# A decoder on eight cores: wide attentions attended quad by quad, output rows reordered by the loads, and a new order of work

## The chip, the cores and the metric

The kernel runs on the eight cores of one Trainium2 chip. Each core computes two of the sixteen samples by itself; nothing is exchanged between cores. The metric is the device time of the slowest core in microseconds (us). The engines are TensorE (PE), VectorE (DVE), ScalarE (ACT), GpSimd (POOL) and SyncE (SP), which issues loads and stores.

## The reference

Every sample is 128 rows of 256 columns in float32. Three blocks follow one another, each with a residual:

```python
x = x + attn(layernorm(x), WQ, WK, WV, WO)             # 16 heads of 16, causal
x = x + xattn(layernorm(x), ctx, ctx, W_q, b_q, ...)   # 16 heads of 16, keys and values from ctx
x = x + ffn(layernorm(x))                              # two layers, below

# attn, xattn
scores = einsum('bhqd,bhkd->bhqk', Q, K) / sqrt(16)    # attn: masked above the diagonal
attn   = einsum('bhqk,bhkd->bhqd', softmax(scores), V)
out    = heads side by side @ W_o.T + b_o              # attn: WO, no bias

# one layer of ffn, twice (8 heads of 64)
h = shift_token(x)             # the right half of the columns comes from the row before
q, k, v = split(h @ wqkv)
q, k = rotary_xpos(l2norm(q) * qs, l2norm(k) * ksc)
x = x + local_attention(q, k, v) @ wo
h = layernorm(shift_token(x)) * lg + lb
a, g = split(h @ w1 + b1)      # 682 columns each
x = x + (a * gelu(g)) @ w2 + b2
```

With 128 rows the local attention has one window, so it is causal over the sample.

## The kernel before, in words

A core has two samples, 0 and 1. Each has four phases of attention: SELF and CROSS ("wide", sixteen heads of 16 columns, context length 128), LOCAL0 and LOCAL1 (eight heads of 64); an MLP follows each local one. Each sample has four PSUM banks, B[0] to B[3], which serve everything in turn.

What every engine does and in which order is written out by hand in one string, `ORDER`: a list of steps with the sample ahead. Each engine goes through the whole list (`follow`) and issues those steps for which it has a function, in that order; semaphores count what is ready. So a step that waits holds up all later steps of its engine, of both samples.

A wide attention of one sample runs as follows. The rows are normalised ("statistics", "deviations" on GpSimd, which raises the variance to the power -1/2, "normalise"), transposed ("transpose rows", "read rows"), and projected to queries, keys and values. Keys and values are laid out twice with zeroes (`own_2`, `spread_values`), so that a pair of heads (e = 0, 1) shares 32 rows. The scores of 16 heads fill the four banks, four heads ("a quad", bank i) each: `wide_scores`, row strip i of the array for quad i, with heads (t, e) in it. Per quad there follow: "maximum" (VectorE, L893), "exponentials" (ScalarE, L1054, four instructions with the row sums), "transposes" (TensorE, L696, back into the quad's bank), "read transposes" (VectorE, L912), "row sums" (a reciprocal, L906) and "spread shares" (GpSimd, L1126). When all four quads are there, "transpose shares" (L705), "read shares" (ScalarE, L1071) and "attend" (L717) follow: 16 matmuls into bank 1, quad i on column strip i, both transposed halves t. Then "read outputs" (L919) scales all 256 columns, "output projection" (L744) multiplies two halves of 128 rows with `wo_self` or `wo_cross` into bank 0, and "add" (L938) adds the residual. In the cross attention the residual with the output bias, `XB`, is made by GpSimd; the bias itself takes in b_v through the output weights: "spread bias" (L925, VectorE, waits for `ld_cross`), "output bias" (TensorE) and "add output bias".

A local attention works in two groups of four heads: "project heads", "squares" (ScalarE), "sums" (VectorE, L943, L946), "norms" (GpSimd, L1169, eight columns to the power -1/2), "rotate" (VectorE, one product of 512 columns, L953, and two of 256, L959), "add heads" (VectorE, 512 columns, L964), "normalise keys" (L971), "transpose heads", "read heads", then mask, scores, maximum, exponentials, transposes, shares, attend, output projection in two halves.

The loads are all issued by SyncE in one order; `ident`, `own` and `mask` by ScalarE. SyncE waits once: the last rows of w_2 are written onto rows that "pad" (GpSimd) has cleared, and w_qkv[1], wo_loc[1], w_1[1] and w_2[1] stand behind that.

The twelve matmuls at the start multiply zeroes ("warming").

## Time and profile before

| | |
|---|---|
| median of three runs | 149.39 us (148.55 to 150.16) |
| profiled execution | 148.38 us |
| its span, slowest core (core 5) | 146.8 us (all cores 145.9 to 146.8) |
| TensorE busy (matmuls) | 131.4 us, 89% |
| VectorE, ScalarE, GpSimd busy | 93.1, 77.4, 38.7 us |
| HBM read | 11.92 MB |
| granted TensorE clock, mean by core | 0.998 to 1.000 |

The span runs from the first to the last instruction of a core; the execution's time lies 1.6 us above it. Busy time of TensorE counts each matmul with its modelled end, so a busy stretch is not one at the peak. Lines as L717 are lines of the kernel before.

### The profile page before, as it was taken

The numbers are of one execution on the slowest core, as the hardware profiler recorded it, in microseconds if no ns is written. First come the engines' busy times: TensorE is split into PE (matmuls) and PEld (weight loads), VectorE is DVE, ScalarE is ACT, GpSimd is POOL, SyncE is SP. The second block draws the span as 40 slices with busy tenths as digits, with TensorE's granted clock in tenths as the row PEclk, the third lists the DMA queues.
The fourth block names the chain that finished last, engine by engine and source line by source line (L and its number), as shares of the span: only waits on it lengthen the run. The fifth ranks groups of instructions, "written<-read, shape, count | busy, mean of one in ns | idle before, by whom it ended". The sixth has DMA issues, their size and how long they took to land.

```text
span 146.8 us, 3455 instructions; the slowest of 8 cores (145.9 to 146.8 us)
## 1 busy us (share of the span) xinstructions
PE 131.4 (89%) x980; PEld 102.5 (70%) x980; DVE 93.1 (63%) x248; ACT 77.4 (53%) x291; POOL 38.7 (26%) x77
## 2 busy tenths in 40 slices
PE   5998889999687699699998899999999998899992
PEld 4575756866475487484775798999685676699991
DVE  0333678796888659978855555339769864655332
ACT  3112899723948821458787422332488978521430
POOL 6110012120157304606602030007305702450000
PEclk9999999999999999999999999999999999999999
DMA  3798899999994000000000000000000000000002
GB/s 68 154 316 225 231 297 225 294 290 369 339 307 154 4 0 0 4 0 0 0 4 0 2 0 0 4 0 0 2 4 0 0 2 0 4 0 0 0 4 71
DMA packets 6721, 12.40 MB, mean 84 GB/s; under 512 B 1756, under 2 KB 5552, under 8 KB 6192
## 3 DMA queue, kind: packets, MB, share of 16 engines
q1 hardware_dynamic: 6272, 12.06, 27.2%
q10 hardware_dynamic: 432, 0.13, 0.5%
q8 instruction: 9, 0.15, 0.4%
q14 instruction: 8, 0.07, 0.2%
HBM read 11.92 MB, written 0.26 MB: 83 GB/s over the span
## 4 chain that ended last, share of the span: by engine, by line
PE 59%; ACT 12%; DVE 10%; issue 9%; DMA 4%; POOL 3%; SPq 1%; DVEq 1%; ACTq 0%; POOLq 0%
PE pair L792 13%; PE pair L752 10%; ACT probs L1054 9%; PE pair L801 7%; PE pair L744 5%; DMA X<-in_x 4%; PE pair L696 3%; PE pair L717 3%; PE pair L684 3%; PE pair L728 2%; PE pair L672 2%; PE pair L582 2%; PE pair L705 2%; PE pair L767 2%; POOL rn L1169 2%
## 5 line engine op out<-in xcount | busy, mean ns | idle before, releaser
L1054 ACT ACTIVATE probs<-pair,negmax 128x128 f32<-128x128 f32 x64 | 22.6, 395 | 6.2 <-DVE negmax L893 6.2
L752 PE MATMUL pair<-w_qkv,xL 128*128 128x256 f32 (+1 forms) x80 | 23.0, 426 | 0.1
L792 PEld LDWEIGHTS pair<-hT,w 128*128 128x128 f32 (+1 forms) x176 | 21.9, 190 | 0.7
L792 PE MATMUL pair<-hT,w 128*128 128x128 f32 (+1 forms) x176 | 22.4, 275 | 0.0
L1169 POOL TENSOR_TENSOR rn<-ss,minus_half 128x8 f32<-128x8 f32 x8 | 14.2, 1772 | 29.0 <-DVE ss L946 29.0
L1092 ACT ACTIVATE gate<-pair,b 128x128 f32<-128x128 f32 (+1 forms) x24 | 8.7, 367 | 21.4 <-PE pair L792 21.4
L752 PEld LDWEIGHTS pair<-w_qkv,xL 128*128 128x128 f32 x80 | 14.3, 190 | 4.0 <-issue 2.6
L696 PE MATMUL pair<-ident,probs 128*128 128x128 f32 x96 | 14.4, 278 | 2.5 <-ACT probs L1054 2.4
L1126 POOL COPY share<-rec 128x64 f32<-128x64 f32 (+1 forms) x24 | 7.5, 321 | 29.9 <-DVE rec L906 29.9
L1054 ACT ACTIVATE probs<-pair,negmax,rn 128x128 f32<-128x128 f32 x32 | 14.3, 463 | 1.6 <-DVE negmax L900 1.6
L1054 ACT ACTIVATION_READ_ACCUMULATOR probs<-pair,negmax 128x1 f32 x64 | 15.0, 235 | 0.0
L696 PEld LDWEIGHTS pair<-ident,probs 128*128 128x128 f32 x96 | 10.6, 140 | 6.1 <-issue 5.5
L1115 POOL TENSOR_TENSOR rstd<-vare,minus_half 128x1 f32<-128x1 f32 x10 | 5.5, 547 | 30.7 <-DVE vare L840 30.7
L988 DVE SCALAR_TENSOR_TENSOR heads_T<-pair,b,gate 128x128 f32<-128x128 f32 x20 | 6.9, 348 | 10.1 <-ACT gate L1092 9.9
L893 DVE TENSOR_REDUCE negmax<-pair 128x4 f32<-128x512 f32 x16 | 10.4, 684 | 4.3 <-PE pair L672 4.3
L801 PE MATMUL pair<-w,heads_T 128*128 128x256 f32 x40 | 11.7, 385 | 0.0
L912 DVE COPY pT<-pair 128x512 f32<-128x512 f32 x16 | 10.6, 677 | 0.3 <-issue 0.3
L1075 ACT ACTIVATE sq<-pair 128x512 f32<-128x512 f32 x8 | 4.8, 604 | 9.8 <-PE pair L752 9.8
L744 PE MATMUL pair<-wo_loc,oT 128*128 128x256 f32 x32 | 7.9, 389 | 0.0
L943 DVE TENSOR_REDUCE ss<-sq 128x8 f32<-128x512 f32 x8 | 5.5, 682 | 3.0 <-ACT sq L1075 3.0
L801 PEld LDWEIGHTS pair<-w,heads_T 128*128 128x128 f32 x40 | 6.5, 191 | 0.5
L1054 ACT ACTIVATION_READ_ACCUMULATOR probs<-pair,negmax,rn 128x1 f32 x32 | 6.7, 209 | 0.0
(110 smaller groups left out, 230.2 us busy)
## 6 DMA issues: line engine op xcount, KB each, us to landing
w_qkv<-in_w_qkv SPq DMA_DIRECT2D x2, 1536.0 KB, 14.0
w<-in_w SPq DMA_DIRECT2D x2, 1386.0 KB, 13.7
w<-in_w SPq DMA_DIRECT2D x2, 640.0 KB
wo_loc<-in_wo_loc SPq DMA_DIRECT2D x2, 512.0 KB, 13.2
w_self<-in_w_self SPq DMA_DIRECT2D x3, 256.0 KB, 6.3
w_cross<-in_w_cross SPq DMA_DIRECT2D x1, 768.0 KB, 7.1
X<-in_x SPq DMA_DIRECT2D x2, 128.0 KB, 4.6
C<-in_ctx SPq DMA_DIRECT2D x2, 128.0 KB, 6.2
```

Of the source, the lines that this page charges most:

```text
L696: last = pe.transpose(to, m.probs[j][:, h, :], ident[:])
L744: last = pe.matmul(m.B[PROJ_BANK[phase]][:, 0:D], m.oT[:, t, :], w[:, t, :], start=t == 0, stop=t == tiles - 1)
L752: last = pe.matmul(bank[:, at:at + width], m.xL[:, k, :], w_qkv[l][:, k, col:col + width], start=k == 0, stop=k == KT - 1)
L792: last = pe.matmul(bank[0:n, at:at + P], w_1[l][:, k, col:col + n], m.hT[:, k, :], start=k == 0, stop=k == KT - 1)
L801: last = pe.matmul(m.B[2][:, 0:D], m.hid[f], w_2[l][:, f, :], start=f == 0, stop=f == FT - 1)
L893: dve.tensor_reduce(m.negmax[j][:], m.B[j].rearrange("p (h c) -> p h c", h=QUAD), AX.X, ALU.max, negate=True).then_inc(m.s_negmax_ready, 1)
L912: dve.tensor_copy(m.pT[j][:].rearrange("p h c -> p (h c)"), m.B[j]).then_inc(m.s_pT_ready[j], 1)
L988: dve.scalar_tensor_tensor(m.hid[f][0:nf, :], bank[0:nf, 0:P], b_1[0:nf, l, 0, f:f + 1], m.gate[f % 3][0:nf, :], ALU.add, ALU.mult).then_i ...
L1054: last = act.activation(m.probs[j][:, h, :], block, ACT.Exp, scale=scale, bias=m.negmax[j][:, h:h + 1], accum_out=m.rsum[j][:, h:h + 1])
L1092: act.activation(m.gate[f % 3][0:nf, :], bank[rows, at:at + P], ACT.Gelu, bias=b_1[rows, l, 1, f:f + 1]).then_inc(m.s_gate_ready, 1)
L1126: pool.tensor_copy(to, rec).then_inc(m.s_spread, 1)
L1169: pool.tensor_tensor(m.rn[:, g].rearrange("p w h -> p (w h)"), m.ss[:, g].rearrange("p w h -> p (w h)"), minus_half[:], ALU.pow).then_inc( ...
```

## The change

It has six parts.

1. **Attend by quad.** "attend i" takes one quad: its four heads (t, e) go to four column strips of one output bank, and two quads (b = 0, 1) add up in it, values being shifted by 16 columns with zeroes on the other side. Quads 0 and 1 give the first half of the output rows (bank 0), quads 2 and 3 the second (bank 1). Shares, their transposes, scales, outputs and the projection go by these halves of 128. The last quad's transposes go in two pieces, the first two heads into bank 1 as soon as their exponentials are there ("transposes 3", read by VectorE), the last two into bank 3 ("last transposes", read by ScalarE). The row sums of a half are inverted and spread in one instruction each: two reciprocals instead of four.
2. **Row order.** The output rows now come out in another order, so the rows of `wo_self`, `wo_cross` and the value bias (`b_rows`) are loaded in that order, each by eight loads of 16 partitions. `w_qkv[0]` goes ahead of them, `b_o` behind. "spread bias" waits for all 17 loads of `ld_cross_out`.
3. **Residual by matmul.** The cross attention's residual is a matmul of `XB` with the identity into bank 2, onto which the projection accumulates; the statistics and the normalisation of the local stage read the bank, and "add" only copies it.
4. **Local attention.** Rotation by two products of 512 columns, the sine factors being laid out by head in `rots_sin`; the sum of the keys stays on VectorE, that of the queries goes to GpSimd ("add queries"); the power of eight columns becomes "key norms" and "query norms", four each.
5. **Moved steps.** Reading the context (both samples) and sample 1's self queries go from ScalarE to VectorE; keys are projected ahead of queries; "pad" stands in LOCAL0 instead of SELF; the cross queries are projected into two banks; the exponential and gelu tables are loaded at other places; the first hidden layer waits for its two input halves one by one.
6. **A new `ORDER`** throughout.

The core of the diff: of `ORDER` the new lines around the end of sample 0's self attention, then the loads, then the added lines of the functions (what they replace stands in the listing above):

```diff
+0: transpose shares 0 0, transposes 0 3, read transposes 0 2, read shares 0 0, last transposes 0
+0: read transposes 0 3, attend 0 0, row sums 0 1, read last transposes 0
+1: maximum 0 1
+0: attend 0 1
+0: spread shares 0 1, attend 0 2, attend 0 3, read outputs 0 0
+1: maximum 0 2
+0: transpose shares 0 1, context value projection
+1: maximum 0 3
+0: read shares 0 1
+1: exponentials 0 1
+0: read outputs 0 1, output projection 0 0, output projection 0 1, spread bias
+1: transposes 0 0, exponentials 0 2
+0: add 0, context key projection
+1: row sums 0 0
+0: statistics 1
+1: spread shares 0 0, transposes 0 1
...
             sp.dma_start(b_cols[:], a["b_cols"]).then_inc(ld_cross, 16)
-            sp.dma_start(wo_self[:], a["wo_self"]).then_inc(ld_self_out, 16)
-            sp.dma_start(wo_cross[:], a["wo_cross"]).then_inc(ld_cross_out, 16)
+            sp.dma_start(w_qkv[0][:], a["w_qkv"][0]).then_inc(ld_qkv[0], 16)
+            for at, t, b, e in output_rows():
+                sp.dma_start(wo_self[at:at + QK_DIM], by_chunk(a["wo_self"])[b, e, :, :, t, :]).then_inc(ld_self_out, 16)
+            for at, t, b, e in output_rows():
+                sp.dma_start(wo_cross[at:at + QK_DIM], by_chunk(a["wo_cross"])[b, e, :, :, t, :]).then_inc(ld_cross_out, 16)
+            for at, t, b, e in output_rows():
+                sp.dma_start(b_rows[at:at + QK_DIM], by_chunk(a["b_cols"])[b, e, :, :, 2, :]).then_inc(ld_cross_out, 16)
             sp.dma_start(b_o[:], a["b_o"].broadcast_to([P, D])).then_inc(ld_cross_out, 16)
-            sp.dma_start(w_qkv[0][:], a["w_qkv"][0]).then_inc(ld_qkv[0], 16)
...
             def transpose_probs(m, phase, j):
+                pe.wait_ge(m.s_probs_ready, PIECES_BEFORE[phase] + j + 1)
+                if phase >= LOCAL0:
+                    for h in range(QUAD):
+                        u = h % PAIRS
+                        last = pe.transpose(m.pair[j][:, h // PAIRS, u * P:(u + 1) * P], m.probs[j][:, h, :], ident[:])
+                elif j < QUAD - 1:
+                    for h in range(QUAD):
+                        last = pe.transpose(m.B[j][:, h * P:(h + 1) * P], m.probs[j][:, h, :], ident[:])
+                else:
+                    pe.wait_ge(m.s_pT_ready[FIRST_BANK], phase + 1)
+                    for h in range(2):
+                        last = pe.transpose(m.B[FIRST_BANK][:, h * P:(h + 1) * P], m.probs[j][:, h, :], ident[:])
+                last.then_inc(m.s_pT_bank, 1)
+            def transpose_last(m, phase):
+                pe.wait_ge(m.s_probs_ready, PIECES_BEFORE[phase] + PIECES)
+                for h in range(2):
+                    last = pe.transpose(m.B[QUAD - 1][:, h * P:(h + 1) * P], m.probs[QUAD - 1][:, 2 + h, :], ident[:])
+                last.then_inc(m.s_pT_bank, 1)
+            def transpose_shares(m, phase, g):
+                pe.wait_ge(m.s_spread, 2 * phase + g + 1)
+                if phase <= CROSS:
+                    if g == 0:
+                        pe.wait_ge(m.s_pT_ready[0], phase + 1)
                     else:
+                        pe.wait_ge(m.s_oT_ready, 2 * phase + 1)
+                    pe.transpose(m.B[0][:, 0:P], m.share[:, g * P:(g + 1) * P], ident[:]).then_inc(m.s_scale_bank, 1)
+                    return
                 pe.wait_ge(m.s_pT_ready[g], phase + 1)
                 for u in range(PAIRS):
+                    last = pe.transpose(m.B[SCALE_BANK[phase][g]][:, u * P:(u + 1) * P],
+                                        m.share[:, g * HALF + u * P:g * HALF + (u + 1) * P], ident[:])
                 last.then_inc(m.s_scale_bank, 1)
 
+            def attend_wide(phase, m, i):
 
                 values = m.V if phase == SELF else m.Vc
+                c, b = i // 2, i % 2
+                pe.wait_ge(m.s_pT_ready[i], phase + 1)
+                if i == 0:
+                    pe.wait_ge(m.s_scale_ready, 2 * phase + 1)
+                if i >= 2:
+                    pe.wait_ge(m.s_pT_first, phase + 1)
                 for t in range(KT):
                     for e in range(2):
+                        s, at = 2 * t + e, t * P + i * PAIR + (e - b) * QK_DIM
+                        last = pe.matmul(m.B[OUT_BANK[phase][c]][s * PAIR:(s + 1) * PAIR, 0:P], values[:, e, at:at + PAIR],
+                                         m.pT[i][:, s, :], start=b == 0, stop=b == 1)
+                if b == 1:
+                    last.then_inc(m.s_av_bank, 1)
...
+            def project_out(m, phase, g):
+                w, loaded, loads, tiles = ((wo_self, ld_self_out, PLACES, KT), (wo_cross, ld_cross_out, 2 * PLACES + 1, KT),
                                            (wo_loc[0], ld_loc_out[0], 1, IT), (wo_loc[1], ld_loc_out[1], 1, IT))[phase]
                 pe.wait_ge(loaded, 16 * loads)
+                pe.wait_ge(m.s_oT_ready, 2 * phase + g + 1)
+                if phase == SELF:
+                    pe.wait_ge(m.s_scale_ready, 2)
+                for t in range(tiles // 2 * g, tiles // 2 * (g + 1)):
+                    last = pe.matmul(m.B[PROJ_BANK[phase]][:, 0:D], m.oT[:, t, :], w[:, t, :],
+                                     start=t == 0 and phase != CROSS, stop=t == tiles - 1)
+                if g == 1:
                     last.then_inc(m.s_proj_bank, 1)
+            def residual(m):
+                pe.wait_ge(m.s_xb_ready, 1)
+                pe.wait_ge(m.s_pT_ready[PROJ_BANK[CROSS]], CROSS + 1)
+                pe.matmul(m.B[PROJ_BANK[CROSS]][:, 0:D], ident[:], m.XB[:], start=True, stop=False)
...
+                elif n == LN_CROSS:
+                    dve.wait_ge(m.s_added, ADD_SELF)
+                elif n == LN_LOCAL:
+                    dve.wait_ge(m.s_proj_bank, CROSS + 1)
                 else:
...
+            def reciprocals(m, phase, g):
+                quads = (2, QUAD + 1)[g] if phase <= CROSS else g + 1
+                dve.wait_ge(m.s_probs_ready, PIECES_BEFORE[phase] + quads)
+                dve.reciprocal(group_heads(m.rec, phase, g), group_heads(m.rsum, phase, g)).then_inc(m.s_rec_ready, 1)
 
             def read_pT(m, phase, j):
                 if not pT_on_vector(phase, j):
                     return
+                dve.wait_ge(m.s_pT_bank, PIECES_BEFORE[phase] + j + 1)
+                heads, bank, read = (QUAD, j, m.s_pT_ready[j]) if j < QUAD - 1 else (2, FIRST_BANK, m.s_pT_first)
+                dve.tensor_copy(m.pT[j][:, 0:heads].rearrange("p h c -> p (h c)"), m.B[bank][:, 0:heads * P]).then_inc(read, 1)
+            def read_outputs(m, phase, g):
+                at, n = (g * P, P) if phase <= CROSS else (g * HALF, HALF)
+                dve.wait_ge(m.s_scale_ready, 2 * phase + g + 1)
+                dve.wait_ge(m.s_av_bank, 2 * phase + g + 1)
+                dve.tensor_tensor(m.oT[:].rearrange("p t c -> p (t c)")[:, at:at + n], m.B[OUT_BANK[phase][g]][:, 0:n],
+                                  m.scale[:, at:at + n], ALU.mult).then_inc(m.s_oT_ready, 1)
 
             def spread_bias():
 
-                dve.wait_ge(ld_cross, 32)
+                dve.wait_ge(ld_cross_out, 16 * (2 * PLACES + 1))
+                for t in range(KT):
+                    half = slice(t * P // 2, (t + 1) * P // 2)
+                    dve.tensor_copy(b_v[half], b_rows[half, :, t:t + 1].broadcast_to([P // 2, KT, P])).then_inc(prepared, 1)
...
                 if phase == CROSS:
-                    dve.wait_ge(m.s_xb_ready, 1)
+                    dve.tensor_copy(m.X[:], m.B[PROJ_BANK[CROSS]][:, 0:D]).then_inc(m.s_added, 1)
+                    return
+                to, rows = ((m.X, m.X), None, (m.Y, m.Y), (m.Y, m.Y))[phase]
...
+                                  rots[l][:].unsqueeze(2).broadcast_to([P, 2, QUAD, DH]), ALU.mult).then_inc(m.s_rotated, 1)
+                swapped = x.rearrange("p (h a c) -> p h a c", h=2 * QUAD, a=2)[:, :, ::-1, :]
+                dve.tensor_tensor(m.rb[g].rearrange("p (h a c) -> p h a c", h=2 * QUAD, a=2), swapped,
+                                  rots_sin[l][:].rearrange("p w h (a c) -> p (w h) a c", a=2), ALU.mult).then_inc(m.s_rotated, 1)
 
             def sum_heads(m, l, g):
+                dve.wait_ge(m.s_rotated, 2 * (GROUPS * l + g + 1))
+                dve.tensor_tensor(m.ra[g][:, HALF:], m.ra[g][:, HALF:], m.rb[g][:, HALF:], ALU.add).then_inc(m.s_summed, 1)
...
+            def read_last(m, phase):
+                act.wait_ge(m.s_pT_bank, PIECES_BEFORE[phase] + PIECES)
+                act.copy(m.pT[QUAD - 1][:, 2:QUAD].rearrange("p h c -> p (h c)"),
+                         m.B[QUAD - 1][:, 0:2 * P]).then_inc(m.s_pT_ready[QUAD - 1], 1)
...
+            def norms(m, w, l, g):
+                pool.wait_ge(m.s_sumsq, sums_done(m, l, g))
+                pool.tensor_tensor(m.rn[:, g, w], m.ss[:, g, w], minus_half[:, 0:QUAD], ALU.pow).then_inc(
+                    (m.s_rq_ready, m.s_rk_ready)[w], 1)
+            def add_queries(m, l, g):
+                pool.wait_ge(m.s_rotated, 2 * (GROUPS * l + g + 1))
+                pool.tensor_tensor(m.ra[g][:, 0:HALF], m.ra[g][:, 0:HALF], m.rb[g][:, 0:HALF], ALU.add).then_inc(m.s_q_ready, 1)
...
+def output_rows():
+    for t in range(KT):
+        for e in range(2):
+            for b in range(2):
+                yield t * HALF // 4 + e * PAIR + b * QK_DIM, t, b, e
+def by_chunk(ap):
+    return ap.rearrange("(c b e d) k n -> b e d c k n", c=KT, b=2, e=2)
```

## Rows read from the trace of the kernel before

**Rows 1.** The page's part 1: busy time by engine, share of the span, instructions.

```profile
PE 131.4 (89%) x980; PEld 102.5 (70%) x980; DVE 93.1 (63%) x248; ACT 77.4 (53%) x291; POOL 38.7 (26%) x77
```

**Rows 2.** Busy time in four stretches: length; engines in the page's order; clock, DMA.

```profile
7.57:51.41 43.84, 37.45 (x346) 28.18 (x347) 31.83 (x83) 28.11 (x148) 10.18 (x36) 1.00 0.82 254
51.41:83.82 32.41, 29.65 (x213) 21.56 (x214) 23.87 (x62) 18.38 (x55) 10.19 (x12) 1.00 0.01 1
83.82:103.27 19.45, 19.45 (x136) 17.86 (x134) 10.55 (x29) 5.93 (x16) 3.90 (x4) 1.00 0.00 1
103.27:128.37 25.10, 23.64 (x160) 16.68 (x160) 18.06 (x47) 18.66 (x56) 9.33 (x10) 1.00 0.01 2
```

**Rows 3.** ScalarE's timeline, 30 to 36 us: start, length; in brackets the idle before.

```profile
30.68 0.37 ACT L1016 COPY xT<-pair 128x256 f32<-128x256 f32 x1 [2.02 <-PE pair L575]
...
35.52 0.37 ACT L1054 ACTIVATE probs<-pair,negmax 128x128 f32<-128x128 f32 x1 [3.76 <-DVE negmax L893]
```

**Rows 4.** The chain that ended last, in order of time: start, length, what.

```profile
23.11 1.13 PE pair L582 x8
24.30 1.08 PE pair L717 x32
...
26.08 1.11 PE pair L744 x4
27.29 0.43 DVE X L938
...
51.41 1.96 PE pair L752 x8
...
53.59 1.01 PE pair L717 x32
```

**Rows 5.** Groups by form: copies out of a bank; busy, mean ns of one.

```profile
L912 DVE COPY pT<-pair 128x512 f32<-128x512 f32 x16 | 10.6, 677 | 0.3 <-issue 0.3
...
L1071 ACT COPY scale<-pair 128x256 f32<-128x256 f32 x12 | 4.5, 375 | 3.9 <-PE pair L705 3.9
```

**Rows 6.** SyncE's timeline: start and length of the issue of loads.

```profile
1.06 0.39 SPq L518 DMA_DIRECT2D X<-in_x  x1
...
5.95 0.43 SPq L526 DMA_DIRECT2D b_cols<-in_b_cols  x1
...
9.01 0.76 SPq L530 DMA_DIRECT2D w_qkv<-in_w_qkv  x1
...
11.03 1.17 SPq L534 DMA_DIRECT2D qks<-in_k_scale  x1
...
24.08 0.44 SPq L547 DMA_DIRECT2D w<-in_w  x1
```

**Rows 7.** DMA issues by line: KB each, median us from issue to landing.

```profile
w_qkv<-in_w_qkv SPq DMA_DIRECT2D x2, 1536.0 KB, 14.0
...
X<-in_x SPq DMA_DIRECT2D x2, 128.0 KB, 4.6
...
out<-Y SPq DMA_DIRECT2D x2, 128.0 KB, 1.8
```

**Rows 8.** VectorE's timeline: rotation and sum of sample 0's first head group.

```profile
55.49 0.68 DVE L953 TENSOR_TENSOR wide<-pair,rots 128x512 f32<-128x512 f32 x1
56.08 0.74 DVE L959 TENSOR_TENSOR wide<-pair,rots 128x256 f32<-128x256 f32 x2
56.93 0.69 DVE L964 TENSOR_TENSOR wide<-wide 128x512 f32<-128x512 f32 x1
```

**Rows 9.** Groups by form: the two powers on GpSimd; busy, mean ns of one.

```profile
L1169 POOL TENSOR_TENSOR rn<-ss,minus_half 128x8 f32<-128x8 f32 x8 | 14.2, 1772 | 29.0 <-DVE ss L946 29.0
...
L1115 POOL TENSOR_TENSOR rstd<-vare,minus_half 128x1 f32<-128x1 f32 x10 | 5.5, 547 | 30.7 <-DVE vare L840 30.7
```

**Rows 10.** GpSimd's timeline: the same sum of 256 columns twice.

```profile
87.43 0.73 POOL L1148 TENSOR_TENSOR XB<-Y,b 128x256 f32<-128x256 f32 x1
...
101.75 1.02 POOL L1148 TENSOR_TENSOR XB<-Y,b 128x256 f32<-128x256 f32 x1
```

650 lines of the change are left out of this document (326 added, 324 removed).

## The prediction

> **What bounds the kernel now.** I read the busy shares first. TensorE is busy 89% of the span [rows 1]. A busy share is an average over stages, so next I cut the span where the kernel changes its work [rows 2]; the granted clock stands at the full level, 2.4 GHz, in all four stretches, so no term below is a clock term. Three kinds of stage come out. From 7.57 to 51.41 both samples are in the two wide attentions; TensorE shows 6.4 us without any matmul (43.84 less 37.45). In the first local attention (51.41 to 83.82) it shows 2.8 us, in the second (103.27 to 128.37) 1.5 us. Between them, in the first MLP, it shows none: 19.45 of 19.45. The MLPs are bound by matmuls and nothing in this change makes them shorter. What can be gained is in the attentions, where one sample has to wait for a chain through four engines and the other has nothing ready.
>
> The waits say the same from the side. ScalarE is the busiest helper of a wide attention, sixteen exponentials per sample and phase, yet it stands idle 2.02 us before 30.68 and 3.76 us before 35.52 [rows 3]: all exponentials of the self attention are done and those of the cross attention cannot start. So in that stretch the chain from the last exponential of sample 0 to its next scores sets the time. I then read that chain piece by piece [rows 4]: behind the last transposes stands a context projection (1.13), then one attend of all sixteen heads (1.08) that waits for all four quads, the output scaling, the projection (1.11), and the sum at 27.29.
>
> **The wide attentions, step by step.** The sum is against the profiled execution: 148.38 us, of which 146.8 are its span; the median of three runs is 149.39.
>
> TensorE's work is the same but for one thing: the residual of the cross attention becomes a matmul of 256 columns with the identity. It costs what a quarter of the four-record projection costs twice over, some 0.45 us per sample (half of the 0.86 to 1.11 of a projection), inside the schedule below. The attends were on four column strips before too: 32 records in 1.01 to 1.08 us. The packing saves nothing; what changes is that a quad can be attended once it is read, so that only the last one is left when the exponentials end.
>
> I place the new order by hand with durations of the trace. Reading the context (both samples) and the queries of sample 1 leave ScalarE, about 0.4 us each; sample 0's self exponentials then end 0.6 sooner, at 20.8. The last quad's transposes are read half by VectorE and half by ScalarE, 256 columns each (about 0.38, against 0.68 for 512 [rows 5]). Attend 2 and 3 follow at about 21.8 and 22.1. The second shares go over GpSimd, TensorE and ScalarE, and stand behind a quad of sample 1's exponentials on ScalarE (1.4), so their copy ends at 23.4; second outputs 23.75; second projection half ends 24.4; sum at 24.6, against 27.29 [rows 4]. By the same steps sample 0's cross exponentials start at 33.9 instead of 35.5 [rows 3], sample 1's self sum comes at about 31.7, and sample 0's last cross exponential at about 40. Its local statistics read the projection bank itself. **Sample 0's first head projection then starts at 49.3, against 51.41: 2.1 us less.** By that time sample 1's wide attention is done too. Before, its share transposes (0.2), attend (1.01) and projection (1.11 in [rows 4], 0.9 when it follows directly) stood between sample 0's heads: **another 2.1 us less** of TensorE work in the next stage.
>
> The price of more pieces: sixteen attends become pieces of four matmuls. The bound below is nothing, as pieces fall into TensorE's idle time; above, each of some twelve added pieces costs what 32 records need beyond their columns, at most 0.2 us, 2.4 us. I take **0.3 more**, near the low end, since the wide stage has 6.4 us of cover; if that cover is gone it is the upper bound. The Trainium skill (TensorEngine Tiling (Array Packing), Key Properties) says that changing the tiling mode drains TensorE. The sum goes by the row above, and by the rule it would be the upper bound, 2.4 instead of 0.3.
>
> **The loads, and the new wait.** The output weights come in 16-row pieces: eight loads for wo_self, eight for wo_cross and eight for b_rows, in place of two loads, all in SyncE's one queue and behind w_qkv[0]. In front of the pieces SyncE reaches w_qkv[0] at about 6.4 (where it issues wo_self now) and leaves it at 7.2. b_o stands behind all 24. What an issue costs: the smallest is 0.43; the first twelve take 0.66 each (1.06 to 9.01); the first 26 take 0.89 (1.06 to 24.08); the eleven from 11.03 to 24.08 take 1.19 each, the queue being full [rows 6]. From issue to landing a transfer takes 1.8 us in a quiet queue and 4.6 at the start [rows 7]; I take 3.1 from the start of b_o's issue. So b_o lands at 7.2 + 24 x 0.43 + 1.8 = 19.3 at the least, 26.1 at 0.66, 31.7 at 0.89, 38.9 at 1.19.
>
> Who waits: "spread bias" on VectorE waited for two early loads before and now waits for all seventeen of ld_cross_out, b_o among them. VectorE reaches it at about 24.3, with "add 0" of sample 0, its statistics, and every copy of sample 1's transposes queued behind it. TensorE and ScalarE run dry behind that. The delay is 0 at the least, 1.8 at 0.66, 7.4 at 0.89, 14.6 at 1.19. The pieces are small (32 KB, 16 partitions), which speaks for the quick end; but a load of qks, 32 KB as well, took 1.17 in the full queue [rows 6]. I take 3 us, of which the exponentials of sample 1 that go on hide a fifth: **2.4 us more**.
>
> wo_self itself must be there at 23.5: w_qkv[0] lands at 23.0 now (9.01 + 14.0 [rows 7]) with 0.64 MB in front that is now behind it, so about 20.5, and wo_self 1 us later. Nothing. The pad of w_2 on GpSimd moves from 22 to about 70, and SyncE holds everything from the last piece of w_2[0] on until then. First needed of these are w_2[0] at about 79 and w_qkv[1] at about 90; alone in the queue they have 10 us and more. Nothing, unless a load takes the 14 us it took in a full queue. The factors of the rotation take wider instructions on GpSimd (about 4 us in one go); the first shares of sample 0's cross attention stand behind them until about 38.7, and ScalarE wants them at 40.
>
> **The local attentions.** Per group VectorE has two rotation products instead of three (the two halves take 0.74, a full-width one 0.59 until the next begins), and adds keys only, half of a sum that takes 0.6 [rows 8]; GpSimd raises four key norms by themselves: 0.55 us for one column and 1.77 for eight [rows 9], so about 1.05 for four, 0.7 sooner. The chain from squares to normalised keys is 1.1 us shorter. It is last for one group per sample and stage at most; and sample 1 is 5 us behind sample 0 instead of 10, which brings its key work under sample 0's matmuls. Against it the queries are added on GpSimd, 0.73 us, before the heads can be transposed. TensorE's visible idle time in both stages is 4.3 us [rows 2], and by so much a stage can gain; nothing is the other end. I take **2.5 us less**.
>
> The Trainium skill (SBUF — State Buffer, SBUF: two separate sides) says that a VectorE operation with two SBUF inputs and a GpSimd operation that reads SBUF exclude each other for the whole instruction. The trace agrees as far as it goes: the same GpSimd sum took 0.73 alone and 1.02 beside VectorE's two-SBUF sums [rows 10].
>
> Sum: 148.4 - 2.1 - 2.1 - 2.5 + 0.3 + 2.4 = **144.4 us**.
>
> **The rivals.** *No wait at the bias* (0.27): b_o lands before 24.3, which asks for at most 0.58 us per issue; b_cols took 0.43, the average of no stretch is as low. Then 144.4 - 2.4 = 142.0.
>
> *The wait eats everything and more* (0.09), the slower case: pieces are issued at the full queue's 1.19 us each, b_o lands at 38.9, 14.6 us late, four fifths of it on the path: 148.4 - 6.4 + 11.7 = 153.7. It is slower than before from a delay of 8 us on. Against it: w_qkv[0] has landed by 20.5, the queue behind it is nearly empty, and issues should come down to 0.5 or 0.6 from there.
>
> *The local stages lose* (0.11): GpSimd's sums of the queries hold up the transposes of the heads, and collide with the sum of the keys, which the new order sets beside them. Price: 0.4 (0.73 for 0.35) and 0.3 (1.02 for 0.73) per group, four groups on the path: 2.8 more in place of 2.5 less, 149.7.
>
> *It does nothing* (0.05): the MLPs wait for TensorE alone, and time won ahead of them is lost again because both samples come to them at once: 148.4. For it: the windows of the MLP are already full; against it: work that begins sooner there ends sooner.
>
> The forecast itself, with a wait of 0.5 to 6 us at the bias, has 0.48. Its own range is 142.5 to 147.
>
> **How the numbers follow.** A measurement of this kernel tells 1% from nothing at best: runs spread from 148.55 to 150.16. Low end: no wait at the bias, and all of the 4.3 us in the local stages less a little: 140.5. High end: a delay of 7.4 us instead of 3 gives 147.9, and the local rival 149.7; I stop at 149. Faster by over 1% is below 147.9: all of the forecast and the quick rival, and a little of the others, 0.78. Within 1%: most of the local rival and the one in which nothing happens, 0.13. Slower: the long wait, 0.09.
>
> **What the profile after would show.** Right: VectorE's sum of sample 0 at 25 to 28, behind an idle stretch at the copy of b_rows whose releaser is a DMA; SyncE issuing b_o between 20 and 28; cross exponentials of sample 0 from about 34 plus the delay; head projections of sample 0 at 49 to 52 with no share transposes, attends or projections of sample 1 behind them; MLP windows full as before; key norms of about 1.05 us. Wrong: a wait of TensorE for wo_self or w_2; first heads later than 52; a local stage that is not shorter than 30 us although sample 1's wide work has left it; GpSimd's query sums near 1 us and heads' transposes waiting for them.

## The result, and the profile after

The changed kernel takes 144.94 us (median of four runs, 144.87 to 145.2), the kernel before beside it 149.18 (148.55 to 150.16): a ratio of 0.9713, 95% interval 0.9657 to 0.977. The forecast was 144.4. The total came out, but not by the sum that led to it: two of its terms, -2.1 and +2.4, measured zero and had opposite signs. That the total is near is in good part luck.

The profiled execution has spans of 142.0 to 142.9 us, all clocks at 1.000. First the busy shares [rows 1] of core 5, the slowest in both kernels.

```profile
PE 131.2 (92%) x984; PEld 102.7 (72%) x984; DVE 90.9 (64%) x240; ACT 79.2 (55%) x297; POOL 46.1 (32%) x85
```

TensorE does the same work in 4 us less. To see where, I cut the span at marks that both kernels have: the first products of a stage on TensorE. The four stretches are the wide attentions, the first local stage, the first layers up to sample 0's next heads, and the second local stage (columns as in [rows 2]).

```profile
7.57:51.36 43.79, 40.07 (x388) 29.77 (x388) 33.61 (x84) 28.82 (x154) 10.36 (x26) 1.00 0.55 156
51.36:79.44 28.08, 26.91 (x175) 19.54 (x174) 20.92 (x54) 18.09 (x54) 14.81 (x21) 1.00 0.24 65
79.44:90.28 10.84, 10.84 (x88) 10.51 (x86) 4.87 (x16) 3.04 (x11) 1.28 (x2) 1.00 0.75 227
90.28:124.25 33.97, 31.99 (x209) 23.97 (x207) 22.28 (x56) 21.41 (x62) 14.63 (x19) 1.00 0.01 1
```

The last two are cut otherwise than in [rows 2], where the mark at 103.27 lies 7 us behind sample 0's next heads. The kernel before, cut at the same marks:

```profile
83.82:96.32 12.50, 12.50 (x97) 11.68 (x96) 6.07 (x19) 3.63 (x11) 1.25 (x2) 1.00 0.01 1
96.32:128.37 32.05, 30.59 (x199) 22.86 (x198) 22.54 (x58) 20.95 (x61) 11.98 (x12) 1.00 0.01 2
```

By core 5's TensorE timeline, both kernels:

| from, to | before | after | difference |
|---|---|---|---|
| start to sample 0's self projection | 26.08 | 24.38 | -1.70 |
| to sample 0's first heads | 25.33 | 26.98 | +1.65 |
| first local stage, to its first layer | 32.41 | 28.08 | -4.33 |
| to sample 0's next heads | 12.50 | 10.84 | -1.66 |
| second local stage, to its first layer | 32.05 | 33.97 | +1.92 |
| to the end | 18.43 | 18.65 | +0.2 |

Each stretch from the first heads on repeats within 0.1 us on all eight cores of either kernel, the last one up to its last product (15.78 before, 15.73 after). That makes them a finer measure than the median: below I give them as "wide" (the second line), "local 0", "middle" and "local 1". **All of the gain lies in the first local stage.** The heads start where they did.

The middle and local 1 have to be read together. TensorE's busy time falls by 1.66 us in the one and rises by 1.40 in the other, because ten matmuls of sample 1's MLP (eight of the first layer, two of the second) now stand behind sample 0's next heads. So most of the +1.92 is moved work; idle time in local 1 grows by 0.5, from 1.46 to 1.98. In the first local stage 38 matmuls are gone, which are just sample 1's last share transposes, attends and projection (2, 32 and 4): busy time falls by 2.7 us, idle time by 1.6 (2.76 to 1.17). And sample 1's first heads start 5.39 us behind sample 0's, against 10.5 to 10.6 before, on every core: the 5 instead of 10 that the prediction named.

The predicted wait at the bias first: SyncE's issues [rows 6], then VectorE's copy of b_rows and sample 0's sum (27.29 in [rows 4]), core 5.

```profile
6.09 0.54 SPq L565 DMA_DIRECT2D w_qkv<-in_w_qkv  x1
6.68 4.53 SPq L567 DMA_DIRECT2D wo_self<-in_wo_self  x8
11.26 3.85 SPq L569 DMA_DIRECT2D wo_cross<-in_wo_cross  x8
15.14 4.00 SPq L571 DMA_DIRECT2D b_rows<-in_b_cols  x8
19.19 0.43 SPq L572 DMA_DIRECT2D b_o<-in_b_o  x1
```

```profile
24.26 0.60 DVE L1023 COPY b_v<-b_rows 64x256 f32<-64x256 f32 x2
25.51 0.42 DVE L1037 TENSOR_TENSOR X<-pair,X 128x256 f32<-128x256 f32 x1 [0.65 <-PE pair L815]
```

24 pieces take 12.5 us, 0.52 each. b_o lands 4.6 us after its issue, at 23.7, which is 0.5 us before the copy is due, and the copy stands with no idle time before it. Of the eight cores only core 7 shows a wait that moves anything: 1.19 us, of which 0.7 is in its wide stretch.

Next, why the heads did not start at 49.3: ScalarE's, VectorE's and TensorE's rows between the first cross exponential (35.52 in [rows 3]) and the first heads.

```profile
34.97 0.37 ACT L1158 ACTIVATE probs<-pair,negmax 128x128 f32<-128x128 f32 x1 [3.81 <-DVE negmax L987]
...
42.63 0.50 ACT L1166 COPY pT<-pair 128x256 f32<-128x256 f32 x1
...
44.26 0.43 ACT L1179 COPY scale<-pair 128x128 f32<-128x128 f32 x1
...
47.16 0.49 ACT L1179 COPY scale<-pair 128x128 f32<-128x128 f32 x1
```

```profile
46.41 0.43 DVE L916 BATCH_NORM_STATS2 bn<-pair 128x6 f32<-128x256 f32 x1
```

```profile
48.94 0.66 PE L785 MATMUL pair<-pT,Vc 128*32 128x128 f32 x16 [0.31 <-DVE pT L1008]
49.59 0.30 PE L765 MATMUL pair<-ident,share 128*128 128x128 f32 x1
49.73 0.40 PE L617 MATMUL pair<-ident,C 128*128 128x128 f32 x2
...
51.36 0.81 PE L830 MATMUL pair<-w_qkv,xL 128*128 128x256 f32 x3
```

From 34.97 to 47.4 ScalarE shows no idle time at all: 32 exponentials, one about every 0.34 us, and the copies. Sample 0's two last small copies stand behind a quad of sample 1 each (42.63 and 44.26, its last exponential having ended at 41.1), so its statistics come at 46.41, and its rows are transposed behind sample 1's attends. Two things had been left out of the hand placement: that ScalarE fills up in this stretch, and that TensorE serves sample 1 in between.

The two new kinds of GpSimd work, by form: four norms in 1042 ns (estimate 1.05), the query sums in 735 (estimate 0.73).

```profile
L1284 POOL TENSOR_TENSOR rn<-ss,minus_half 128x4 f32<-128x4 f32 x16 | 16.6, 1042 | 13.8 <-DVE ss L1048 13.8
L1289 POOL TENSOR_TENSOR wide<-wide 128x256 f32<-128x256 f32 x8 | 5.9, 735 | 9.6 <-DVE wide L1058 9.5
```

### The profile page after: what moved, and what is told of

The parts are those of the page before. It is cut to its first block, busy times and chain, and to the rows that moved or that the text cites. A ratio compares the mean times of both kernels' runs of the same rounds, so it can differ in the third digit from the quotient of the medians.

```text
span 142.9 us, 3557 instructions; the slowest of 8 cores (142.0 to 142.9 us)
## 1 busy us (share of the span) xinstructions
PE 131.2 (92%) x984; PEld 102.7 (72%) x984; DVE 90.9 (64%) x240; ACT 79.2 (55%) x297; POOL 46.1 (32%) x85
## 4 chain that ended last, share of the span: by engine, by line
PE 69%; DVE 7%; ACT 5%; issue 5%; DMA 5%; POOL 4%; SPq 2%; DVEq 0%; ACTq 0%; POOLq 0%
PE pair L871 14%; PE pair L830 12%; PE pair L880 7%; PE pair L815 6%; DMA w_self<-in_w_self 5%; ACT probs L1158 4%; PE pair L744 3%; POOL rots_sin L1277 2%; PE pair L732 2%; PE pair L845 2%; PE pair L631 2%; PE pair L797 2%; PE pair L785 2%; PE pair L624 2%; PE pair L741 2%
## 5 line engine op out<-in xcount | busy, mean ns | idle before, releaser
L1284 POOL TENSOR_TENSOR rn<-ss,minus_half 128x4 f32<-128x4 f32 x16 | 16.6, 1042 | 13.8 <-DVE ss L1048 13.8
L1158 ACT ACTIVATION_READ_ACCUMULATOR probs<-pair,negmax 128x1 f32 x64 | 17.2, 277 | 0.0
L1239 POOL COPY share<-rec 128x128 f32<-128x128 f32 (+1 forms) x16 | 5.5, 344 | 30.9 <-DVE rec L1001 30.9
L1087 DVE SCALAR_TENSOR_TENSOR heads_T<-pair,b,gate 128x128 f32<-128x128 f32 x20 | 6.9, 349 | 10.6 <-ACT gate L1208 10.6
L987 DVE TENSOR_REDUCE negmax<-pair 128x4 f32<-128x512 f32 x16 | 10.5, 680 | 2.2 <-PE pair L720 2.0
L880 PE MATMUL pair<-w,heads_T 128*128 128x256 f32 x40 | 10.8, 380 | 0.0
L1008 DVE COPY pT<-pair 128x512 f32<-128x512 f32 (+1 forms) x16 | 9.3, 610 | 0.6 <-PE pair L748 0.3
L1289 POOL TENSOR_TENSOR wide<-wide 128x256 f32<-128x256 f32 x8 | 5.9, 735 | 9.6 <-DVE wide L1058 9.5
L1055 DVE TENSOR_TENSOR wide<-pair,rots 128x512 f32<-128x512 f32 x8 | 5.5, 686 | 4.6 <-ACT sq L1191 4.5
L1179 ACT COPY scale<-pair 128x128 f32<-128x128 f32 (+1 forms) x16 | 5.7, 359 | 4.6 <-PE pair L765 2.7
L1199 ACT COPY heads_T<-pair 128x512 f32<-128x512 f32 x8 | 4.7, 586 | 6.5 <-PE pair L845 6.5
L1015 DVE TENSOR_TENSOR oT<-pair,scale 128x128 f32<-128x128 f32 (+1 forms) x16 | 5.7, 353 | 3.7 <-ACT scale L1179 3.2
## 6 DMA issues: line engine op xcount, KB each, us to landing
w_qkv<-in_w_qkv SPq DMA_DIRECT2D x2, 1536.0 KB, 10.5
```

The costliest lines, as they stand in the source:

```text
L880: last = pe.matmul(m.B[2][:, 0:D], m.hid[f], w_2[l][:, f, :], start=f == 0, stop=f == FT - 1)
L987: dve.tensor_reduce(m.negmax[j][:], m.B[j].rearrange("p (h c) -> p h c", h=QUAD), AX.X, ALU.max, negate=True).then_inc(m.s_negmax_ready, 1)
L1008: dve.tensor_copy(m.pT[j][:, 0:heads].rearrange("p h c -> p (h c)"), m.B[bank][:, 0:heads * P]).then_inc(read, 1)
L1015: dve.tensor_tensor(m.oT[:].rearrange("p t c -> p (t c)")[:, at:at + n], m.B[OUT_BANK[phase][g]][:, 0:n], m.scale[:, at:at + n], ALU.mult) ...
L1087: dve.scalar_tensor_tensor(m.hid[f][0:nf, :], bank[0:nf, 0:P], b_1[0:nf, l, 0, f:f + 1], m.gate[f % 3][0:nf, :], ALU.add, ALU.mult).then_i ...
L1158: last = act.activation(m.probs[j][:, h, :], block, ACT.Exp, scale=scale, bias=m.negmax[j][:, h:h + 1], accum_out=m.rsum[:, at:at + 1])
```

## Experiments

Three groups of four kernels ran, each group on one chip. Unless said otherwise a kernel is the changed one with the edit shown, and computes the same.

**The wide part alone.**

```diff
-0: project heads 0 0
-1: statistics 2, add 1, deviations 2
-0: project heads 0 1, squares 0 0
+0: pad, project heads 0 0, squares 0 0, sums 0 0, project heads 0 1, key norms 0 0, query norms 0 0, rotate 0 0, squares 0 1, add queries 0 0
+0: add keys 0 0, project values 0
+1: add 1
...
```

> The changed kernel up to sample 1's second half of the cross projection; from there the steps of the old order (local attentions and MLPs), with the new instructions of the local stage. Theory A (the traces: both samples' wide work is done at 51.4 and was done at 57.4 before, and the first local stage is 2.2 us shorter by its order and operations, the second not at all): this kernel keeps the 2 us of the wide part and loses most of the 2.2, about 146.5 to 147.5. Rival B (the wide part is all of the gain, the rest of the order is neutral): 144.5 to 145.3. Rival C (the local order is what pays): 148.5 and more.

**The local part alone.**

```diff
-OUT_BANK = ((0, 1), (0, 1), (0, 1), (0, 1))
-PROJ_BANK = (0, 2, 2, 2)
+OUT_BANK = (1, 1, (0, 1), (0, 1))
+PROJ_BANK = (0, 0, 2, 2)
...
```

> The wide attentions, their loads and the order up to sample 1's cross residual as before; behind it the new local operations in the new order. Theory A: 2.2 us under the kernel before, about 147. Rival B: no gain, 149.2. Rival C: nearly all of the gain, 145 to 146.

Measured: 151.72 us (ratio 1.0131, 1.004 to 1.0222) and 151.08 (1.0122, 1.0051 to 1.0193). Each half alone is slower than the kernel before, by a little over 1%. Of the six theories only the first kernel's C has the number, and its reason, that the local order pays, is refuted by the second kernel. Part of both losses is the clock: with the wide part alone the two cores that kept it and hardly waited at the bias (3 and 7) have spans of 146.0 and 146.3, level with the 145.9 to 146.8 before, and with the local part alone the two that kept it (0 and 6) have 147.8 and 147.6. On cores at full clock the stretches are (wide, local 0, middle, local 1): 27.0, 31.5, 12.5, 32.1 for the wide part alone and 25.3, 32.7, 10.8, 34.1 for the local part alone, against 27.0, 28.1, 10.8, 34.0 with both. So local 0 (32.4 before) is 0.9 shorter by the first, no shorter by the second, and 4.3 shorter by the two together. Two stretches of the first local stage show the reason: first the wide part alone (core 3), then the local part alone (core 0), then both (core 3) (length, PE busy, PEld, DVE, ACT, POOL, clock, DMA).

```profile
56.00:60.00 4.00, 1.38 (x6) 0.42 (x4) 3.58 (x11) 1.17 (x2) 3.18 (x5) 1.00 0.99 275
60.00:64.00 4.00, 3.87 (x26) 3.28 (x27) 2.96 (x6) 1.00 (x4) 2.19 (x3) 1.00 0.92 292
```

```profile
56.00:60.00 4.00, 3.25 (x12) 1.76 (x10) 2.52 (x7) 0.60 (x1) 2.67 (x4) 1.00 0.00 0
60.00:64.00 4.00, 2.70 (x15) 2.27 (x16) 3.07 (x7) 1.15 (x4) 1.79 (x2) 1.00 0.02 4
```

```profile
56.00:60.00 4.00, 4.00 (x23) 3.43 (x21) 3.89 (x9) 1.66 (x3) 3.41 (x4) 1.00 0.00 0
60.00:64.00 4.00, 4.00 (x29) 2.31 (x26) 3.61 (x10) 2.96 (x11) 2.69 (x3) 1.00 0.00 0
```

What TensorE waits for, two rows of the first kernel and two of the second:

```profile
58.39 0.63 PE L831 MATMUL pair<-ident,wide 128*128 128x128 f32 x4 [1.64 <-POOL wide L1275]
...
60.05 0.38 PE L681 MATMUL pair<-mask,ident 128*128 128x256 bf16 x2 [1.03 <-ACT heads_T L1185]
```

```profile
60.58 0.41 PE L583 MATMUL pair<-ident,C 128*128 128x128 f32 x2 [1.33 <-DVE C L871]
...
61.71 1.97 PE L760 MATMUL pair<-w_qkv,xL 128*128 128x256 f32 x8 [0.72 <-ACT xL L1027]
```

In the old order TensorE is idle for 2.6 of 4 us while sample 0's first group is made ready (its filler, sample 1's wide work, is gone). What it waits for last there is not the keys but GpSimd's query sum, which this kernel sets behind both powers and which takes 0.96 us at that place; so the size of that hole is in part this mixture's own. (The DMA share of 0.99 is loads that this kernel starts earlier, as its "pad" stands at the head of the stage; neither row waits for them.) In the new order it is idle for 2.0 us when sample 1 comes late, as sample 1's rows and heads are that order's filler. With both there is no hole. The distance between the two samples' first heads says the same: 5.39 us with both, but 10.0 and 10.2 with one half alone, on cores at full clock. The rest of the loss, on other cores, is the clock (below).

**Loads, and the query sum.** The output weights unreordered (so its outputs mix up the heads), and one sum of 512 columns on VectorE.

```diff
-            for at, t, b, e in output_rows():
-                sp.dma_start(wo_self[at:at + QK_DIM], by_chunk(a["wo_self"])[b, e, :, :, t, :]).then_inc(ld_self_out, 16)
+            sp.dma_start(wo_self[:], a["wo_self"]).then_inc(ld_self_out, 16)
...
```

> The changed kernel with the output weights, the value bias rows and b_o loaded by four whole loads ahead of w_qkv[0], as before; the rows are then not reordered, so the outputs of the two wide attentions meet the wrong weight rows. Theory A (the traced wait at the bias copy is nothing, b_o is issued at 19.2): no difference, 144.7 to 145.2. Rival D (24 small loads disturb the early loads of keys, context and w_cross although none is waited for by name): 143.5 to 144.3.

```diff
-                dve.tensor_tensor(m.ra[g][:, HALF:], m.ra[g][:, HALF:], m.rb[g][:, HALF:], ALU.add).then_inc(m.s_summed, 1)
+                dve.tensor_tensor(m.ra[g], m.ra[g], m.rb[g], ALU.add).then_inc(m.s_summed, 1)
```

> The changed kernel with queries and keys added in one VectorE instruction of 512 columns, nothing added on GpSimd. Prediction's step (keys alone are ready 0.26 us sooner, queries come from GpSimd in 0.73 us beside it): 0.3 to 1 us slower than the changed kernel, 145.2 to 146. Rival E (GpSimd's sum delays key norms and blocks VectorE's sums of two operands): 0.3 to 1 us faster.

Measured: 144.64 us (0.972, 0.9643 to 0.9797): theory A, the pieces cost nothing that the median shows. And 147.05 (0.9853, 0.9782 to 0.9924): local 0 took 28.77 on every core, local 1 34.23 or, on cores 0 and 6, 35.55. The sum on GpSimd is worth 0.7 and 0.3 us, so the prediction's step holds in the stages; the total lies above its range, with the clock on those two cores and waits of up to 1.5 us at the bias on top.

**The changed kernel again, the wait, and the norms.**

> The changed kernel itself, unaltered, as the reference for the three runs that share its chip. Both theories: 0.971 of the kernel before, 144.5 to 145.5 us, all clocks at or near 1.000; first head projection of sample 0 at 50.6 to 51.4, first layers at 78.7 to 79.5 and 123.5 to 124.4. If it comes out 1 us or more away from that, the differences of under 1 us between kernels on other chips say nothing.

Measured: 145.35 us (0.9746, 0.9681 to 0.9811); local 0, middle and local 1 as in the first execution of the changed kernel within 0.05. Core 7 waited 1.60 us for b_o.

```diff
-            sp.dma_start(b_o[:], a["b_o"].broadcast_to([P, D])).then_inc(ld_cross_out, 16)
...
                 sp.dma_start(b_2[:, l, :], a["b2"][l:l + 1, :].broadcast_to([P, D])).then_inc(ld_mlp, 16)
+            sp.dma_start(b_o[:], a["b_o"].broadcast_to([P, D])).then_inc(ld_cross_out, 16)
```

> The changed kernel with the one load of b_o issued seven small loads later, behind the biases of the MLP, so that it is issued at about 27.4 and lands at about 32, where the copy of b_rows on VectorE is due at 24.3. This puts in the wait of 7 us that the prediction feared and that did not come. Theory A (the prediction's own pass-through of four fifths): 5.6 to 6 us more, 150.5 to 151. Theory B (the wait stands in front of sample 0's self sum, and everything of both samples comes behind it, so it passes whole, and the gap of TensorE costs clock on top): 7 to 9 more, 152 to 154. Theory C (the idle time that ScalarE has before its cross exponentials, 3.8 us, takes up half of it): 3 to 4 more, 148 to 149.

Measured: 160.05 us (1.0748, 1.0669 to 1.0827). The wait was 15.7 us on the slowest core, over twice what was planned: b_o, issued at 28.11, landed 11.7 us later, not 4.6.

```profile
28.11 0.43 SPq L583 DMA_DIRECT2D b_o<-in_b_o  x1
```

```profile
39.89 0.61 DVE L1023 COPY b_v<-b_rows 64x256 f32<-64x256 f32 x2 [15.68 <-DMA b_o<-in_b_o]
```

That core's span is 158.7, 16.0 above the 142.7 that it has in the changed kernel, the clock of 0.50 around the end of the gap (36 to 44 us) included. So the loss is as long as the wait, and theory B has the mechanism; all three mis-sized the landing. How much of the 16.0 is the clock was not separated, but short waits on cores at full clock can be read by themselves: 2.46 us in the early table below made the wide stretch 1.94 longer (28.94), 2.96 in the wide part alone 2.43 (29.43, core 1). Only the first 0.5 us is free. It is idle time that VectorE has between the copy and sample 0's sum in any case (0.65 before 25.51), and what is beyond it passes whole.

```diff
-                pool.tensor_tensor(m.rn[:, g, w], m.ss[:, g, w], minus_half[:, 0:QUAD], ALU.pow).then_inc(
+                pool.tensor_tensor(m.rn[:, g].rearrange("p w h -> p (w h)"), m.ss[:, g].rearrange("p w h -> p (w h)"), minus_half[:], ALU.pow).then_inc(
...
```

> In the changed kernel GpSimd raises eight columns to the power -1/2 in one instruction, at the place of the key norms, for queries and keys, as the kernel before did; the query norms' own instruction is gone. One instruction took 1.77 there, two take 1.04 each. Theory A (the keys' chain is last in each group and the split is what made the local stages shorter): 0.7 us later per group on the path, one to four groups: 0.7 to 2.8 more, 145.6 to 147.7. Theory B (the keys' norms are hidden under TensorE's work of the other sample): nothing, 144.5 to 145.4, or 0.3 less, as GpSimd has 0.3 less work per group.

Measured: 149.22 us (1.0015, 0.9981 to 1.0049): undoing this one part takes back the whole gain. Local 0 is 29.54 (+1.45), local 1 35.17 on cores 4, 6 and 7 (+1.2) and 36.51 on the five others. Theory A, its upper end, and the clock. Two stretches of local 1 on core 0 and then on core 4:

```profile
110.00:114.00 4.00, 2.39 (x9) 0.87 (x7) 3.17 (x9) 3.03 (x11) 2.69 (x3) 1.00 0.00 0
114.00:118.00 4.00, 3.51 (x22) 2.40 (x24) 3.03 (x7) 1.45 (x3) 2.66 (x3) 0.60 0.00 0
```

```profile
110.00:114.00 4.00, 2.42 (x9) 0.90 (x7) 3.17 (x9) 3.05 (x11) 2.67 (x3) 1.00 0.00 0
114.00:118.00 4.00, 3.48 (x34) 2.45 (x36) 3.67 (x8) 1.53 (x4) 3.07 (x4) 1.00 0.00 0
```

**Heads first.** Sample 0's copies and heads ahead of sample 1's last quads.

```diff
 0: row sums 1 1, last transposes 1, read transposes 1 2, spread shares 1 1, attend 1 0, attend 1 1
-0: read transposes 1 3
-1: maximum 1 2
-0: residual, read last transposes 1
-1: exponentials 1 1, transposes 1 0
+0: read outputs 1 0, read transposes 1 3, residual, transpose shares 1 1, read last transposes 1, read shares 1 1
+0: attend 1 2, attend 1 3
+1: maximum 1 2, exponentials 1 1, transposes 1 0
...
```

> Only the written-out order between sample 0's last cross exponential and its second group of heads is changed: ScalarE's two small copies of sample 0 (the last transposes and the second shares) come ahead of sample 1's second quad of exponentials instead of behind its first and second, and sample 0's second projection half, statistics, normalisation and first heads go ahead of sample 1's last two quads. All work is kept. By the durations of the changed kernel's trace the second shares are read at 43.2 instead of 44.3, the statistics start at 44.8 instead of 46.4, and the first head projection at 49 to 49.5 instead of 51.4, which is the start that the prediction had; sample 1's share transposes, two attends, residual and projection (3 us of TensorE) then stand between the heads, as they did in the kernel before. Theory A (the heads' start is a term of its own, as the prediction added it): 1.5 to 2 less, 143 to 143.5. Theory B (only the total of wide work decides, and ScalarE's 32 exponentials back to back set when that is done, whatever comes first): the same, 144.5 to 145.5. Theory C (sample 1 is further behind, as in the kernel before, and the first local stage loses what it gained): 1 to 2 more, 146 to 147.

Measured: 156.05 us (1.0477, 1.0419 to 1.0536). On core 1 the heads start at 49.72, as planned, but local 0 takes 39.8 instead of 28.1. Theory C has the sign; none has the size. Core 1, around the heads and around sample 1's (which come at 64.1, not 56.3, 14.4 us behind sample 0's):

```profile
44.00:48.00 4.00, 1.47 (x10) 1.07 (x9) 3.44 (x9) 3.36 (x20) 0.80 (x2) 1.00 0.01 4
48.00:52.00 4.00, 3.59 (x15) 2.75 (x16) 1.19 (x4) 0.60 (x3) 0.29 (x1) 0.59 0.00 0
60.00:64.00 4.00, 0.66 (x2) 0.29 (x2) 3.70 (x9) 0.50 (x3) 2.25 (x3) 0.80 0.00 0
64.00:68.00 4.00, 3.92 (x10) 3.12 (x11) 0.48 (x2) 0.50 (x2) 1.09 (x1) 0.50 0.00 0
```

TensorE stands idle 2.5 us ahead of the heads and 3.3 us ahead of sample 1's rows, and after each its clock is at or near the lower level, 1.2 GHz. An early start that empties TensorE behind it costs far more than it brings.

**Attends at the end.**

```diff
                 if i == 0:
+                    pe.wait_ge(m.s_pT_ready[QUAD - 1], phase + 1)
                     pe.wait_ge(m.s_scale_ready, 2 * phase + 1)
...
```

> The changed kernel, but in both wide phases of both samples no quad is attended before the last quad's transposes are read: the four attends stand together, as the one attend of the kernel before did. This undoes the attending by quad and keeps its pieces. Two attends of 0.6 us each, which the changed kernel does while it waits for the last exponentials, then come behind them, so 0.6 us is added to each sample's chain in each phase (half of the 1.14 to 1.21 that four take). Theory A (each chain passes it on): 1.2 us by phase and sample pair, 1.2 to 2.4 more in all, 146.3 to 147.5 by the 145.1 of the changed kernel (mean of its two medians). Theory B (TensorE has other work at that time, and the quads bring nothing but the room they were meant to fill): within 0.5 us, 144.6 to 145.6. Theory C (the idle time of TensorE becomes long enough in one place for the granted clock to fall, as with the joint norms): 3 us or more.

Measured: 148.1 us (0.9916, 0.988 to 0.9953), clocks 0.998 to 1.000. The wide stretch is 28.98 on all cores against 26.99; everything later is unchanged. Theory A by the stretches: attending by quad is worth 2.0 us there, and some 0.5 more before sample 0's projection (24.4 to 24.9, against 23.6 to 24.4, where starts scatter by as much). The median lies 0.6 above the theory's range.

**Residual on VectorE.**

```diff
-                    dve.tensor_copy(m.X[:], m.B[PROJ_BANK[CROSS]][:, 0:D]).then_inc(m.s_added, 1)
+                    dve.tensor_tensor(m.X[:], m.B[PROJ_BANK[CROSS]][:, 0:D], m.XB[:], ALU.add).then_inc(m.s_added, 1)
...
-0: statistics 2
+0: add 1, statistics 2
...
```

> The changed kernel with the cross attention's residual added by VectorE again (X = bank + XB, 0.42 us, before the statistics, which read X) in place of TensorE's product with the identity (0.49 to 0.67 for two records, each sample) and VectorE's plain copy. Theory A (the residual by matmul shortens both samples' chains): sample 0's statistics start 0.4 later and so does all behind them, 0.4 to 0.8 more, 145.5 to 145.9. Theory B (sample 0's row transposes at 49.3 stand behind sample 1's attends on TensorE anyway, and sample 1's heads behind sample 0's): the chains hide it, and TensorE has 0.5 us less to do by sample: 0.5 to 1.0 less, 144.1 to 144.6.

Measured: 146.47 us (0.9827, 0.9776 to 0.9879). Wide 27.60 (+0.6), local 0 28.15 (+0.07). Theory A, with 0.7 us in the stages; the median is 1.1 above the changed kernel's of 145.35 on another chip, and three cores of the profiled execution waited 1.3 to 1.6 us at the bias.

**Early cross.** On top of the early table, next.

```diff
-0: cross projection
-1: read shares 0 1, read outputs 0 1, output projection 0 0
-0: add output bias, cross queries
+0: cross projection, context keys 0
+1: attend 0 0, read last transposes 0, attend 0 1, spread shares 0 1
+0: cross queries
...
+0: scores 1
+1: read shares 0 1, read outputs 0 1, output projection 0 0
+0: add output bias
```

> The kernel with the early exponential table, and in it only the order between sample 0's self sum and its cross scores changed: normalise, transpose and read sample 0's rows ahead of sample 1's share transposes, its cross projection ahead of sample 1's four attends, its cross queries ahead of sample 1's output scaling. By the durations of the trace its cross projection starts at 28.3 to 28.6 instead of 29.9 (clock of an undisturbed core) and its cross exponentials at 32.5 to 33 instead of 34.2, which is the 33.9 of the prediction or better; the idle 3.81 us of ScalarE before them shrinks to about 2.3; sample 1's self sum comes 0.3 to 1 us later. Theory A (the exponentials back to back end earlier by what they start earlier): 0.8 to 1.5 us less than with the early table alone. Theory B (sample 1's chain bounds the end of the wide stage, and the idle time reappears in the middle): the same within 0.5 us. Theory C (that idle time costs clock): 1.5 or more above it.

Measured: 149.03 us (0.9997, 0.9955 to 1.0039); a miss of the edit itself. The scores use a bank that "add output bias" still had to read, and I had put that last:

```profile
33.62 1.15 PE L719 MATMUL pair<-wide,qT 32*128 32x256 f32 x16 [1.30 <-DVE b_o L1027]
```

Cross exponentials started at 38.17 on core 5, and sample 1's self sum came 10.1 us behind sample 0's instead of 7.2. It says nothing on theories A and B.

**Early table.** In the changed kernel the load of the exponential table stands in front of the exponentials of local 1, as the step placed to load a table names the one already there.

```diff
-0: add keys 1 1, add queries 1 1, gelu table 1
+0: add keys 1 1, add queries 1 1, exponential table 1
...
```

> The changed kernel with one step exchanged: where sample 0 in its second local attention names the gelu table, which ScalarE holds already (the step takes 0.21 at 98.65 and loads nothing), it names the exponential table, and the same step at the kernel's end is dropped. All arithmetic is kept. The load of 1.28 us, which stands at 102.67 to 103.95 in front of sample 0's first exponentials of that stage, moves to 98.9 in ScalarE's idle time. Sample 1's squares then start at 104.4 instead of 105.7 and VectorE's rotation at 105.1 instead of 106.4. Theory A (ScalarE's chain sets the second local stage, which gained nothing by the change for that reason): the idle 0.46 before 108.94 and 0.94 before 110.50 of TensorE go, 1.2 to 1.4 less, 143.7 to 143.9. Theory B (the heads of sample 1 on TensorE, done at 104.4, and VectorE's queue bound it just as well): 0 to 0.5 less, 144.6 to 145.1. Rival C: the load delays the copy of the local values at 99.37 by 0.8 and with it nothing that is late: no effect either way.

ScalarE and TensorE, core 5: first the changed kernel, then this one.

```profile
103.43 1.28 ACT L1158 ACT_TABLE_LOAD   x1 [0.33 <-DVE negmax L994]
...
111.25 0.63 PE L845 MATMUL pair<-ident,wide 128*128 128x128 f32 x4 [0.94 <-DVE wide L1070]
```

```profile
99.38 1.28 ACT L1212 ACT_TABLE_LOAD   x1
...
110.20 0.63 PE L844 MATMUL pair<-ident,wide 128*128 128x128 f32 x4
```

Local 1 is 32.95 instead of 33.97 on all eight cores: 1.0 us, the 0.94 gap, while the gap of 0.44 before the transposes stays. Theory A, a little less than priced. The table page of the Trainium skill (ScalarE activation tables: per-element evaluation and per-set limits, What a function is on this engine) has functions of different sets one load of 1283 ns apart; the trace agrees, 1.28. Yet the median is 145.4 (0.9746, 0.9691 to 0.9801), no better than the changed kernel. In the profiled execution the five cores that waited less than 0.9 us at the bias have spans of 141.2 to 141.9 (142.0 to 142.9 before the edit); core 2 waited 2.46 us for b_o and has 144.0.

```profile
27.21 0.61 DVE L1022 COPY b_v<-b_rows 64x256 f32<-64x256 f32 x2 [2.46 <-DMA b_o<-in_b_o]
```

So the gain is shown in the stage and not in the time. The early table with plain loads was not tried.

## Why the prediction was right in sum and wrong in most of its terms

- **Heads at 49.3: the step that failed** (-2.1, measured 0: 51.36 for 51.41). Sample 0's self sum came at 25.5 (24.6 planned, 27.29 before), its cross exponentials began at 34.97 (33.9 planned) and ended at 41.1 (40 planned). So 1.1 us of the 2.1 was missing by then; the other 1.0 went behind them, where ScalarE is full, and its queue and TensorE's serve sample 1 in between. Heads first showed that an earlier start, forced by the order, costs more than it brings.
- **The wait at the bias** (+2.4, measured 0 on core 5). The issue took 0.52 per piece, below the 0.58 that the quick rival asked for; the forecast's own case, 0.66 and more, did not happen. The landing was mis-sized the other way, 4.6 us for 3.1, so b_o came with only 0.5 us to spare. The wait is not gone: cores waited up to 3.0 us in some executions (core 1 of the wide part alone), and as the slowest core counts, it hides the early table's gain in the profiled execution. The pass-through of four fifths fits waits of 2.5 to 3 us, but not for its reason: 0.5 us of idle time is used up first, and the rest passes whole. By this reading, an estimate, the 7.4 us of the upper bound would cost 6.9, not 5.9. (Two readings were off and changed little: the smallest issue in [rows 6] is 0.39, not 0.43, and the pieces of b_rows are 0.2 KB, not 32.)
- **Sample 1's wide work out of the local stage** (-2.1). Right: its last cross projection comes at 50.45 (56.37 before), ahead of sample 0's heads. The stage has those 38 matmuls less and 2.7 us less of busy time; it is 4.3 us shorter.
- **The local stages' own gain** (-2.5; with 2.1 taken off for sample 1's work, -2.2 is left in the first, and +0.3 in middle and second together). By idle time it is -1.6 in the first and +0.5 in the second. Size near, place wrong: both stages were to gain. The joint norms alone cost 2.65 us without any clock, more than the 2.5 that the prediction gave both stages for a key chain that is last once per sample and stage. The rival in which the MLP gives the time back does not hold: MLP work was moved from the middle to local 1, which by itself costs and brings nothing. The table load holds 1.0 us of local 1. The kernel before loads it in that stage too (at 106.84), ahead of its first exponentials, and there TensorE is idle for less than 0.1 us between 96.3 and 114.0.
- **Pieces of the attends** (+0.3): not seen by itself. Four that stand together take 1.08 us (early cross, at 30.81), as one attend of 32 matmuls did before, so the upper bound of 2.4 is not borne out there. The attends' position is worth 2.0 us or more, a term that the prediction had only inside the heads' start.
- **GpSimd's query sums**, the local rival: 735 ns on average and 801 at most in the changed kernel, not near 1 us; taking them back to VectorE costs 1 us. In the wide part alone, with the old order, one took 0.96 and TensorE waited for it, so the rival is refuted for this order only.

Measured on core 5 the terms are 0, -4.3, +0.3 and +0.2 at the end: -3.8, beside a span that fell by 3.9. What the sum missed most is that the parts do not add: undone one at a time, norms, attends, residual and query sum cost 2.65, 2.0, 0.7 and 1.0 us in the stages, together 6.3 of a gain of 4, and each half alone gives no time that the span shows.
